# Graph attention on one core: segment flags computed in the gather stage, and one compare for four one-hots

## The edit

The three loads of ids move from the softmax block to the block of the gathers, and the flags made from them are computed on VectorE after the third step of that block; five tiles for the flags now live through both blocks. Instructions of these that don't depend on each other no longer wait for each other. In `gat_sums` one compare over four tiles, with both operands broadcast, takes the place of four compares with a scalar.

```diff
@@ gat_rows
+        @block.sync
+        def _(sp):
+            for n, name in enumerate(("prv_r", "dst_r", "nxt_r")):
+                sp.dma_start(ids[:, n, :], A[name]).then_inc(S["gw_loaded"], 16)
...
+            step = stepper(v, S["gw_setup"], [0])
             for s in range(STEPS):
                 stats(s)
                 scale(s)
+                if s == 2:
+                    v.wait_ge(S["gw_loaded"], 48)
+                    step(v.tensor_copy(idf[:], ids[:]))
+                    v.tensor_tensor(same[:], idf[:, 0, :], idf[:, 1, :], ALU.is_equal)
+                    step(v.tensor_tensor(nxt[:], idf[:, 2, :], idf[:, 1, :], ALU.is_equal))
+                    v.tensor_scalar(end[:], nxt[:], -1.0, 1.0, ALU.mult, ALU.add)
+                    v.tensor_scalar(pen[:], same[:], -1.0, FAR, ALU.add, ALU.mult)
+                    v.tensor_reduce(flags[:, 1:2], nxt[:], AX_X, ALU.min)
+                    step(v.tensor_reduce(flags[:, 0:1], same[:], AX_X, ALU.min))
+                    step(v.tensor_scalar(flags[:, 2:3], flags[:, 0:1], -1.0, FAR, ALU.add, ALU.mult))
@@ gat_weights
-        @block.sync
-        def _(sp):
-            for n, name in enumerate(("prv_r", "dst_r", "nxt_r")):
-                sp.dma_start(ids[:, n, :], A[name]).then_inc(S["gw_loaded"], 16)
...
-            v.wait_ge(S["gw_loaded"], 48)
-            step(v.tensor_copy(idf[:], ids[:]))
-            step(v.tensor_tensor(same[:], idf[:, 0, :], idf[:, 1, :], ALU.is_equal))
-            step(v.tensor_tensor(nxt[:], idf[:, 2, :], idf[:, 1, :], ALU.is_equal))
-            step(v.tensor_scalar(end[:], nxt[:], -1.0, 1.0, ALU.mult, ALU.add))
-            step(v.tensor_scalar(pen[:], same[:], -1.0, FAR, ALU.add, ALU.mult))
-            step(v.tensor_reduce(small[:, 2, 0:1], same[:], AX_X, ALU.min))
-            step(v.tensor_reduce(small[:, 2, 1:2], nxt[:], AX_X, ALU.min))
-            step(v.tensor_scalar(small[:, 2, 2:3], small[:, 2, 0:1], -1.0, FAR, ALU.add, ALU.mult))
@@ gat_sums
-                for j in range(GROUP):
-                    i = s * GROUP + j
-                    ins = v.tensor_scalar(tile(oh[:, b, :], j), K["iota"][:], K["seg"][:, i:i + 1], None, ALU.is_equal)
-                ins.then_inc(S["hot"], 1)
+                v.tensor_tensor(oh[:, b, :].rearrange("p (j n) -> p j n", j=GROUP),
+                                K["iota"][:].unsqueeze(1).to_broadcast([P, GROUP, P]),
+                                K["seg"][:, s * GROUP:(s + 1) * GROUP].unsqueeze(2).to_broadcast([P, GROUP, P]), ALU.is_equal
+                                ).then_inc(S["hot"], 1)
```

More of the change, by code:

```diff
@@ L1190, in gat_rows @@
         G = K["sums"][:].rearrange("p (i w) -> p i w", w=XT_W)
+        N, L = HALF, 2 * P
+        ids = c.sb("gw_ids", [N, 3, L], I32); idf = c.sb("gw_idf", [N, 3, L])
+        same, nxt, end, pen, flags = (K[m] for m in ("gw_same", "gw_next", "gw_end", "gw_pen", "gw_flags"))
         block = st.enter_context(nc.Block())
@@ L1311, in gat_weights @@
         ex = c.sb("gw_ex", [N, CHANNELS, L]); M = c.sb("gw_total", [N, CHANNELS, L]); tmp = c.sb("gw_tmp", [N, CHANNELS, L])
-        ids = c.sb("gw_ids", [N, 3, L], I32); idf = c.sb("gw_idf", [N, 3, L])
-        same = c.sb("gw_same", [N, L]); nxt = c.sb("gw_next", [N, L]); end = c.sb("gw_end", [N, L]); pen = c.sb("gw_pen", [N, L])
-        small = c.sb("gw_small", [N, 4, 8]); line = c.sb("gw_line", [32, 2, N + 1]); carry = c.sb("gw_carry", [N, 8]); ends = c.sb("gw_ends_rows", [32, 2, N])
+        same, nxt, end, pen, flags = (K[m] for m in ("gw_same", "gw_next", "gw_end", "gw_pen", "gw_flags"))
+        small = c.sb("gw_small", [N, 2, 8]); line = c.sb("gw_line", [32, 2, N + 1]); carry = c.sb("gw_carry", [N, 8]); ends = c.sb("gw_ends_rows", [32, 2, N])
         pA = [c.ps(f"gw_pA{n}", [N, 2, L]) for n in range(2)]; pL = c.ps("gw_pL", [32, 2, N]); pC = c.ps("gw_pC", [N, 8])
@@ L1370, in _ @@
                 step(v.tensor_tensor_scan(F[:, h, :], pen[:], A_[:, h, :], -FAR, ALU.add, ALU.max))
-            across(small[:, 2, 2:3], F[:, 0:H, L - 1], H, False, ALU.add)
+            across(flags[:, 2:3], F[:, 0:H, L - 1], H, False, ALU.add)
             for h in range(H):
@@ L1376, in _ @@
                 step(v.tensor_tensor_scan(M[:, h, :][:, ::-1], nxt[:, ::-1], tmp[:, h, :][:, ::-1], 0.0, ALU.mult, ALU.add))
-            across(small[:, 2, 1:2], M[:, 0:H, 0], H, True, ALU.mult)
+            across(flags[:, 1:2], M[:, 0:H, 0], H, True, ALU.mult)
             for h in range(H):
@@ L1384, in _ @@
                 step(v.tensor_tensor_scan(F[:, h, :], same[:], ex[:, h, :], 0.0, ALU.mult, ALU.add))
-            across(small[:, 2, 0:1], F[:, :, L - 1], CHANNELS, False, ALU.mult)
+            across(flags[:, 0:1], F[:, :, L - 1], CHANNELS, False, ALU.mult)
             for h in range(CHANNELS):
@@ L1390, in _ @@
                 step(v.tensor_tensor_scan(M[:, h, :][:, ::-1], nxt[:, ::-1], tmp[:, h, :][:, ::-1], 0.0, ALU.mult, ALU.add))
-            across(small[:, 2, 1:2], M[:, :, 0], CHANNELS, True, ALU.mult)
+            across(flags[:, 1:2], M[:, :, 0], CHANNELS, True, ALU.mult)
             for h in range(CHANNELS):
@@ L1708 @@
 gat_turned gat_product gat_hT gat_kept gat_normed gat_bn gat_mv gat_sd gat_rs gat_nm
-gw_loaded gw_vector gw_ends gw_ends_turned gw_line gw_carry gw_alpha gw_alpha_turned gw_diff gw_exp gw_weights gw_weights_turned
+gw_loaded gw_setup gw_vector gw_ends gw_ends_turned gw_line gw_carry gw_alpha gw_alpha_turned gw_diff gw_exp gw_weights gw_weights_turned
 gs_weighted gs_end_cleared""".split()
@@ L1773, in program @@
             K["nought"] = c2.sb("nought", [P, W])
+            for name, wide in (("gw_same", 2 * P), ("gw_next", 2 * P), ("gw_end", 2 * P), ("gw_pen", 2 * P), ("gw_flags", 3)):
+                K[name] = c2.sb(name, [HALF, wide])
             with nc.Block() as block:
```

## What the kernel has to compute

```python
alpha = alpha_src[row] + alpha_dst[col]
alpha = jax.nn.leaky_relu(alpha, NEG_SLOPE)
amax = jax.ops.segment_max(alpha, col, num_segments=n)
ex = jnp.exp(alpha - amax[col])
denom = jax.ops.segment_sum(ex, col, num_segments=n)
alpha = ex / (denom[col] + 1e-16)
msg = xt[row] * alpha[..., None]
out = jax.ops.segment_sum(msg, col, num_segments=n)
```

## Baseline

| what | value |
|---|---|
| median time of three runs | 3491.7 us |
| the profiled execution's own time | 3493.05 us |
| span of its profile | 3491.1 us |
| busy in the whole span: TensorE / VectorE / ScalarE / GpSimd | 2796.3 / 2210.3 / 1803.9 / 2359.5 us |
| gather stage: idle of VectorE ahead of the statistics (L1211), waiting for gathered rows | 364.3 us |
| softmax stage (2111.8 to 2181.8): length; VectorE busy | 70.0 us; 55.05 us |
| weighted sums (2181.8 to 2311.0): length; VectorE busy; GpSimd busy; granted clock of TensorE | 129.2 us; 106.89 us; 51.41 us; 0.67 |
| weighted sums: matmuls of one step (L1499), at the lower clock and in the faster steps | 2.04 us; 1.13 us |
| weighted sums: VectorE compare (L1483), of the 196: median; mean | 280 ns; 356 ns |
| weighted sums: starts of the compares of successive steps | 2205.67, 2208.04, 2210.29, 2212.66, 2214.90, 2217.93, 2220.30 us |
| weighted sums: TensorE idle where GpSimd's multiply ended last | 41.9 us in 20 times |

### Profiler output for the unedited kernel

How to read it: one execution, slowest core, us unless ns; L and a number is a source line. 1 busy time by engine, 2 the same in 40 slices (tenths; PEclk the granted TensorE clock), 3 DMA queues, 4 the chain that set the end, 5 groups by cost and what they waited for, 6 DMA issues and landing times. The chain is left out here.

```text
span 3491.1 us, 65843 instructions
## 1 busy us (share of the span) xinstructions
PE 2796.3 (80%) x17102; PEld 2226.7 (64%) x17102; DVE 2210.3 (63%) x7837; ACT 1803.9 (52%) x3880; POOL 2359.5 (68%) x3396
## 2 busy tenths in 40 slices
PE   5887999999995778994676772665557789899899
PEld 4664666566655677883555551554557779877799
DVE  7776777777874445772222226889976666566665
ACT  9994666666664552223444441248862336533233
POOL 6774888899886775666777770444447765577655
PEclk9998999999997998995555555679989999999999
DMA  3222444444436878992111110048877779899999
GB/s 71 59 59 74 142 154 152 153 154 152 152 124 199 252 245 288 374 354 57 51 51 51 51 49 4 1 146 314 314 255 249 254 249 331 301 349 354 313 327 313
DMA packets 400548, 658.19 MB, mean 189 GB/s; under 512 B 60693, under 2 KB 114786, under 8 KB 400178
## 3 DMA queue, kind: packets, MB, share of 16 engines
q1 hardware_dynamic: 362546, 576.85, 47.9%
q0 software_dynamic: 37632, 77.15, 8.6%
HBM read 371.07 MB, written 257.00 MB: 180 GB/s over the span
## 5 line engine op out<-in xcount | busy, mean ns | idle before, releaser
L854 POOL DMA_INDIRECT e_rows<-h,src_row x392 | 398.1, 1016 | 119.3 <-issue 116.9
L1576 POOL COPY s_win<-sums 128x128 f32 x784 | 197.1, 294 | 172.5 <-PE s_pW L1680 150.2
L1211 DVE BATCH_NORM_STATS2 gat_bn<-gat_rows_in 128x6 f32<-128x128 f32 x392 | 80.6, 278 | 364.3 <-DMA gat_rows_in<-x,dst_row 364.3
L932 ACT ACTIVATE e_side_T<-e_pT 128x512 f32<-128x512 f32 x196 | 106.7, 594 | 361.5 <-PE e_pT L981 358.7
L887 DVE TENSOR_TENSOR sums<-sums,e_pS 128x128 f32 x588 | 169.8, 289 | 194.0 <-PE e_pS L973 112.1
L973 PE MATMUL e_pS<-e_hot,e_rows 128*128 128x128 f32 x1176 | 173.5, 293 | 135.1 <-DMA e_rows<-h,src_row 102.8
L973 PEld LDWEIGHTS e_pS<-e_hot,e_rows 128*128 128x128 f32 x1176 | 149.8, 200 | 157.8 <-DMA e_rows<-h,src_row 118.9
L172 POOL DMA_INDIRECT e_rows<-in_x,src_row x196 | 199.6, 1019 | 71.9 <-issue 58.5
L1201 POOL DMA_INDIRECT gat_rows_in<-x,src_row x196 | 195.3, 996 | 70.7 <-issue 59.4
L1281 PE MATMUL gat_pT<-ident,gat_h 128*128 128x128 f32 x392 | 96.4, 428 | 178.2 <-ACT gat_h L1246 178.2
L854 POOL DMA_INDIRECT e_rows<-g,src_row x196 | 195.9, 999 | 59.7 <-issue 56.0
(11 more groups left out here) (314 smaller groups left out, 8692.9 us busy)
## 6 DMA issues: line engine op xcount, KB each, us to landing
e_side_rows<-h SPq DMA_DIRECT2D x196, 256.0 KB
gru_x<-in_x SPq DMA_DIRECT2D x98, 256.0 KB, 2.8
gru_win<-sums SPq DMA_DIRECT2D x392, 64.0 KB, 1.9
x<-gru_x SPq DMA_DIRECT2D x98, 256.0 KB, 2.2
h<-gru_h SPq DMA_DIRECT2D x98, 256.0 KB, 2.0
q<-e_side_out SPq DMA_DIRECT2D x98, 256.0 KB
gin_x<-x SPq DMA_DIRECT2D x98, 256.0 KB, 5.6
gin_q<-q SPq DMA_DIRECT2D x98, 256.0 KB, 5.8
```

Source lines behind the costliest of these rows:

```text
L854: pool.indirect_dma_start(g[:, k * GROUP + j, :], None, table, bass.IndirectOffsetOnAxis(K["src_row"][:, i:i + 1], 0), bounds_check=NODES_ ...
L932: act.activation(sT[:, q % 2, :], pT[q % 2][:], ACT.Identity).then_inc(sT_s, 1)
L1576: ins = pool.tensor_copy(tile(win[:, q % 2, :], j), Z[:, bass.ds(at[j], P)])
```

## Timing with the edit

New time over old: 0.9949, so faster.

The kernel after takes 3475.52 us (median of five runs, 3473.26 to 3478.03), the kernel before in the same rounds 3494.38 us (3491.38 to 3495.64): a ratio of 0.9949 with a 95% interval of 0.9934 to 0.9963, or 12.9 to 23.1 us less. The profiled execution took 3475.03 us, its span is 3473.1 us against 3491.1 us.

What follows compares the result with a forecast made beforehand. The prediction took VectorE to bound the softmax setup and a ring of VectorE and TensorE to set the weighted sums: 3491.7 - 6.0 (flags) - 2.6 (compare) = 3483.1 us, range 3476 to 3488.

Steps and rivals of the forecast that it cites:

- The flags: Softmax block: with loads and eight flag instructions moved to the gather stage, the four alpha instructions start at once, 6.0 us less.
- the term of 2.6 us: Weighted sums: the wide compare saves about 0.1 us in each of 29 short steps, none in about 20 long ones.
- a ring over two steps: Weighted sums: additions, compares and matmuls follow each other, two steps costing about 4.62 us; a step falls by 0.19 / 2.
- these steps gain nothing: Weighted sums: in about 20 steps near 3.0 us the wide compare also waits for GpSimd, then needs as long as before.
- the wide compare would not wait for GpSimd at all (3467 us): Weighted sums: the 20 long steps would lose 0.8 us each, time near 3467 us; no separate chance given.
- it would turn all short steps into long ones (3506 us): Weighted sums: wide compare holds or loses shared access throughout, 29 short steps become 3.0 us, +21 us; chance of slower 0.04.

## Afterwards

### Why the prediction was right on the direction and the flags, and wrong on the compare's size

The main cause of the outcome: in the weighted sums VectorE is the engine that sets the pace, and nearly every microsecond that its compares (the one-hots of the segment numbers) give up comes off the stage. One compare for four tiles takes 0.68 us where four took 0.87 us, and the compares' busy time fell from 57.6 to 44.5 us while the stage fell from 130.1 to 118.7 us. With the wide compare as the only change the kernel ran at 0.9968 of the time before, and the stage took 119.9 us. The second cause is the setup of the softmax, the segment flags that are now made in the gather stage: 6.1 us.

The forecast was 3483 us with a range of 3476 to 3488 us; 3475.52 us is 0.5 us below that range. That it came so near is partly luck: the forecast started from 3491.7 us, and in the rounds of the kernel after the kernel before took 3494.38 us. By the change itself the miss is larger: 8.6 us less were forecast, and 18.9 us less were measured (12.9 to 23.1).

**The flags: right, in size too.** The forecast took 6.0 us off, the time from the start of the softmax block to the first instruction that stays in it, and added nothing for the flags' new place. The softmax stage went from 70.0 to 63.9 us, the gather stage from 531.9 to 532.2 us. The flags take 2.7 us of VectorE there, and VectorE then still waits 5.2 us for rows. With the flags moved alone the time fell to 0.9987 of before (0.9978 to 0.9996) in the second of two timings, where the first had left it open (0.9993, 0.9983 to 1.0002), and the softmax stage took 63.9 and 63.8 us.

**The compare: the term of 2.6 us was mis-sized; the sums stage lost 11.4 us.** The forecast let the compare's saving count by half in 29 of the 49 steps (four tiles of edges each) and not at all in the other 20. Measured from the first compare to the last addition it went from 129.9 to 118.4 us. Counted step by step in the two traces, from the third compare to the last, with a step called long if its compares took over 0.1 us more than the usual 0.87 or 0.68 us:

| term | before | after | share of the gain | forecast |
|---|---|---|---|---|
| up to the third compare | 7.12 us | 5.38 us | 1.7 us | left out |
| long steps, each | 2.99 us (17) | 2.78 us (13) | 17 x 0.21 = 3.5 us | 0 |
| short steps, each | 2.34 us (29) | 2.21 us (33) | 29 x 0.13 = 3.7 us | 2.6 us |
| four long steps fewer | | | 4 x (2.78 - 2.21) = 2.3 us | 0 |
| after the last compare | 4.24 us | 3.92 us | 0.3 us | left out |

- The short steps. The forecast had additions, compares and matmuls wait for each other in a ring over two steps, so that half of the compare's 0.19 us would count. For pairs of steps at the lower clock that holds: after the change their starts are 2.37 and 2.06 us apart, 2.22 us on average, against 2.31 us before.
```profile
2207.75 0.68 DVE L1484 TENSOR_TENSOR gs_hot<-iota,seg 128x512 f32<-128x512 f32 x1
2210.12 0.68 DVE L1484 TENSOR_TENSOR gs_hot<-iota,seg 128x512 f32<-128x512 f32 x1
2212.18 0.69 DVE L1484 TENSOR_TENSOR gs_hot<-iota,seg 128x512 f32<-128x512 f32 x1
```
  But where the matmuls take 1.13 us VectorE does not wait for them, and there a step gets nearly all of it: from 2.24 to 2.06 us, in two kernels in which GpSimd's multiply was kept clear of the compares. The mix of both kinds gave 0.13 us a step, where 0.1 us was forecast.
- The long steps. In these GpSimd's multiply of the values by the weights keeps the compares waiting. Of the wide compare the forecast said: "after it needs as long as before, so these steps gain nothing". That was the step that failed most: 3.5 + 2.3 = 5.8 us. The compare does wait for GpSimd as forecast (1.53 us where 0.68 us is its work), but its own work behind the wait is also shorter: 1.53 us against 1.66 us for four when the multiply is 0.06 us ahead. That is 0.13 us of the 0.21 us; the rest is that in more of the long steps the multiply had begun earlier. There are also fewer long steps: 17 in each of three profiles with narrow compares (the kernel before, and two of the kernel with the flags moved alone), and 13 in both with wide ones (the kernel after, and the wide compare alone). The reading is that one instruction can't be entered halfway. Before, the multiply could begin between two of the four compares, and did so in 6 of the 17 long steps, as here, where the four took 1.69 us:
```profile
2230.14 1.69 DVE L1483 TENSOR_SCALAR gs_hot<-iota,seg 128x128 f32<-128x128 f32 x4
2230.70 1.05 POOL L1447 TENSOR_TENSOR gs_weighted<-sums,edge_weight 128x512 f32<-128x512 f32 x1 [1.03 <-PE gs_pS L1499]
```
  After, in 16 steps the multiply began inside a wide compare, and none of these compares took over 0.69 us. One that came 0.15 us into the compare took 1.45 us itself, and it had that time to spare: GpSimd is busy 53.8 of 118.7 us. No run separates this from the changed timing of the steps as the reason for four fewer.
- The start. The first three multiplies find free buffers and run at once, and before the change the first eight narrow compares ran against them:
```profile
2181.76 3.05 POOL L1447 TENSOR_TENSOR gs_weighted<-sums,edge_weight 128x512 f32<-128x512 f32 x3 [92.34 <-SPq L1433]
2181.78 4.10 DVE L1483 TENSOR_SCALAR gs_hot<-iota,seg 128x128 f32<-128x128 f32 x8 [0.54 <-PEq L1308]
```
  After, two wide ones take 3.03 us:
```profile
2178.40 4.95 POOL L1450 TENSOR_TENSOR gs_weighted<-sums,edge_weight 128x512 f32<-128x512 f32 x4 [86.19 <-SPq L1436]
2178.41 3.03 DVE L1484 TENSOR_TENSOR gs_hot<-iota,seg 128x512 f32<-128x512 f32 x2 [0.54 <-PEq L1327]
```

**Work or waiting.** At 0.867 us for four narrow compares and 0.684 us for a wide one, 49 steps of work cost 42.5 and 33.5 us. That leaves 15.1 us of waiting for GpSimd before and 11.0 us after: of the 13.1 us that the compares gave up, 9.0 are work and 4.1 are waiting. The profile puts 1.5 us of VectorE's waiting down to the matmuls before and 3.6 us after, 2.1 us more, which is about what the stage did not get back (13.1 against 11.4 us). That the waiting is GpSimd's multiply is shown: with one added wait that starts the multiply of a step only after the compares of two steps earlier, beside VectorE's additions, the narrow compares fell to 44.9 us in all and the stage to 116.5 us, and with wide compares to 35.2 us and 106.8 us. Between these two the stage and the compares both differ by 9.7 us.

The page "SBUF — State Buffer" of the Trainium skill, in its section on SBUF's two separate sides, says that a pair of ports is shared by GpSimd and by VectorE where it has two SBUF inputs (then only against a GpSimd instruction that reads SBUF) or is in a mode that uses two ports, and that the pair is an exclusive lock that the first to start holds for its whole instruction. The traces agree on who waits: the four narrow compares took 1.66 us and the wide one 1.53 us when a multiply had started 0.06 us ahead, a multiply took 1.45 us when a wide compare had started 0.15 us ahead, and the additions, one of whose inputs comes from PSUM, took about 1.54 us in nearly every step, beside the multiply and without it, whichever had started first. They also show the cost: in all 13 long steps after the change the compare ended 1.59 to 1.60 us after the multiply's start, however much later it had started itself, and in the seven steps in which the multiply came 0.15 to 0.45 us into the compare, the multiply ended 1.59 us after the compare's start. Alone the two take 0.68 + 1.05 = 1.73 us, so the second overlaps the first by 0.14 us. The narrow compare has one tensor from SBUF as input and one scalar per partition; by which of the two conditions it contends, no run here shows.

**The rivals.** That the wide compare would not wait for GpSimd at all (3467 us) did not happen: its mean is 911 ns against a median of 684 ns. That it would turn all short steps into long ones (3506 us) did not happen either: of the 46 steps counted above 13 were long.

**What stays open.** The rest of the kernel moved by 2 to 3 us either way between the profiles of before and after, and the start of the gathers alone lies between 1579.7 and 1587.4 us over the profiles of kernels that are the same up to there. How much of the difference between the 17.5 us of the two stages and the 18.9 us of the medians is of that kind can't be told from single profiles.

### What to carry to other kernels

Where an engine is hardly idle in a stage, count a shorter instruction there in full and take off only the waits that the profile newly shows; in this stage a ring through TensorE halved the gain only in the steps in which its matmuls ran at the lower clock. When VectorE and GpSimd both work from SBUF, look at which instructions run beside each other: the fused compare waited once, for 0.85 us (1.53 against 0.68 us) behind a multiply just ahead, and was not held up by one that came later. One extra wait that puts GpSimd's work beside VectorE's additions from PSUM was worth about as much as the fusion (stage 116.5 against 118.7 us), and the two together gave 106.8 us. Setup that needs only inputs cost nothing that the profile shows in a stage where its engine waits for DMA (531.9 and 532.2 us), and all of its 6 us in a serial chain.

### What was not expected of the hardware

The granted clock of TensorE in the sums stage rose as the stage became shorter with the same matmuls: 0.67 of full speed in 130.1 us, 0.71 in 118.7, 0.75 in 116.5 and 0.85 in 106.8 us. The last two are the kernels with the added wait, with narrow and with wide compares. In the last, the matmuls of one step took 1.13 us in 31 of the 49 steps, where the lower clock gives 2.04 us, and of the waiting for TensorE that the faster compare was expected to bring only 2.2 us came. What of this is cause and what is effect these runs don't separate.
